# Expert rows added by turns to two tables, with column sums and an empty slot moved

### Which function is being tuned?

```python
def _L0_attn_ref(X, ...):              # X is the normalized input
    Xn = _layernorm(X, gamma, beta)
    Q, K, V = jnp.split(Xn @ W_in + b_in, 3, axis=-1)
    K, V = _rotary(K, ROT_DIM), _rotary(V, ROT_DIM)
    A = jnp.sum(_cos_sim(K) * _cos_sim(V), axis=-2)      # column sums over tokens
    A = 0.5 * A + 0.5
    return (A[:, None, :] * Q) @ W_out + b_out + X
def _L0_ffn_ref(x, ...):               # 2048 tokens, 256 wide; E=16, K=4, CAP=128
    topk_w, topk_i = jax.lax.top_k(softmax(x @ gate_w.T), K)   # weights normalized
    xg = xpad[buf]                     # up to 128 rows for each expert
    mid = silu(xg @ w_gate) * (xg @ w_up)
    eout = (mid @ w_down) * wbuf[..., None]
    y = zeros.at[buf.reshape(-1)].add(eout.reshape(-1, h))[:T]
    shared = (silu(x @ sw_gate) * (x @ sw_up)) @ sw_down
    return y + shared
x = L0_attn_X                          # 2 x 1024 x 256 float32
xn = _layernorm(x)
return x + _L0_attn_ref(xn, ...) + _L0_ffn_ref(xn, ...)
```

### What does the change do?

- The row adds of even experts go to table `ysum_a`, which still starts as x, and those of odd experts to `ysum_b`, which starts as zeros written by one more DMA. An add waits only for the one before it to the same table.
- At the end both tables are read, `ysum_a` when expert 14's rows are in, `ysum_b` when expert 15's are, the second into `vr_all`; VectorE and GpSimd each add both to their groups of tiles.
- `FILL` has its empty slot at 0 in place of 10, so slots 1 to 10 hold the unit that was one slot earlier. In slot 0 ScalarE and VectorE do the expert's SiLU and gating ahead of part of the shared chunk's work. The sums of squares are spread over the slots anew.
- The first column sums are taken in slot 10 in place of 9; the mixing weights of the first batch are formed one slot later too.
- Two more matmuls on constant data stand ahead of the first values, and the last pair of tiles is stored as two.

```diff
@@ -45,17 +45,18 @@
 
 
 
-FILL = (("S", 0, 2), ("D", 0, 0), ("D", 0, 1), ("S", 1, 0), ("S", 1, 1), ("S", 1, 2), ("D", 1, 0), ("D", 1, 1),
-        ("S", 2, 0), ("S", 2, 1), None, ("S", 2, 2), ("D", 2, 0), ("D", 2, 1), ("S", 3, 0), ("S", 3, 1),
+FILL = (None, ("S", 0, 2), ("D", 0, 0), ("D", 0, 1), ("S", 1, 0), ("S", 1, 1), ("S", 1, 2), ("D", 1, 0), ("D", 1, 1),
+        ("S", 2, 0), ("S", 2, 1), ("S", 2, 2), ("D", 2, 0), ("D", 2, 1), ("S", 3, 0), ("S", 3, 1),
         ("S", 3, 2), ("D", 3, 0), ("D", 3, 1))
 
 KEYS = ((), (0,), (1, 2), (3, 4), (5,), (6,), (7,), (8, 9), (10, 11), (12,), (13,), (14,), (15,), (), (), ())
 
-SUMS = {9: 0, 14: 1}
+TOGETHER = {8: 0, 13: 1}
+SUMS = {10: 0, 14: 1}
 
 M_BANK = (7, 4)
 
-SQUARES = ("", "V4 V5 V6 V7", "K4 K5 K6 K7", "V8 V9 V10", "V11 K8 K9", "K10 K11", "V12 V13 V14", "V15 K12 K13", "K14 K15") + ("",) * 7
+SQUARES = ("V1 V2 V3", "K0 K1 K2 K3", "V4 V5 V6 V7", "K4 K5 K6 K7 V8", "V9 V10 V11 K8", "K9 K10 K11", "V12 V13 V14 V15", "K12 K13 K14 K15") + ("",) * 8
 WEIGHTS = {1: 0, 3: 1, 6: 2, 9: 3}
 MIX_BANK = (2, 3, 5, 1, 2, 3, 5, 1, 4, 0, 2, 3, 5, 1, 4, 0)
 
@@ -98,7 +99,8 @@
             return [sem(f"{name}{i}") for i in range(n)]
 
         rows = nc.dram_tensor("rows", (TOKENS + CAP, ROW), F32, kind="Internal").ap()
-        ysum = nc.dram_tensor("ysum", (TOKENS + CAP, D), F32, kind="Internal").ap()
+
+        ysum = [nc.dram_tensor(n, (TOKENS + CAP, D), F32, kind="Internal").ap() for n in ("ysum_a", "ysum_b")]
 
 
         cst, hst = sb("cst", [P, C_ALL]), sb("hst", [P, H_ALL], F16)
@@ -123,11 +125,12 @@
 
 
         x_all = sb("x_all", [P, TILES, D])
-        k_all = yin = x_all
+        k_all = x_all
         xn_all = sb("xn_all", [P, TILES, XW])
         sh = xn_all[:, :, 1:D + 1]
         xt_all = sb("xt_all", [P, TILES, 2, DC, P], F32R)
         vr_all = sb("vr_all", [P, TILES, VR])
+        yin = (x_all, vr_all)
         st6, mv, rr, vv, nm = sb("st6", [P, G, 6]), sb("mv", [P, TILES, 2]), sb("rr", [P, TILES]), sb("vv", [P, TILES]), sb("nm", [P, TILES])
         pw, s2 = sb("pw", [P, TILES, 2]), sb("s2", [P, TILES])
         nrm, wprod, wtok = sb("nrm", [P, TILES, 2]), sb("wprod", [P, TILES]), sb("wtok", [P, TILES])
@@ -209,8 +212,9 @@
             sem(n) for n in ("rank_done", "ra_done", "rb_done", "hot_done", "oat_done", "oat_pool", "table_done"))
         wd_chain, wd_done, tb_chain, spread_done, slot_done, idx_done = (
             sem(n) for n in ("wd_chain", "wd_done", "tb_chain", "spread_done", "slot_done", "idx_done"))
-        xt_e, xgt_done, gu_done, silu_done, mid_done, d_done, eo_done, scat_done = (
-            sem(n) for n in ("xt_e", "xgt_done", "gu_done", "silu_done", "mid_done", "d_done", "eo_done", "scat_done"))
+        xt_e, xgt_done, gu_done, silu_done, mid_done, d_done, eo_done = (
+            sem(n) for n in ("xt_e", "xgt_done", "gu_done", "silu_done", "mid_done", "d_done", "eo_done"))
+        scat_done = sems("scat_done", 2)
         sh_done, sg_done, sm_done, hi_m, lo_m, dn_done, kept = (
             sem(n) for n in ("sh_done", "sg_done", "sm_done", "hi_m", "lo_m", "dn_done", "kept"))
         vsq_done, ksq_done, wp_done, w_done, prod_done, tab_done, acc_done = (
@@ -219,13 +223,13 @@
             sem(n) for n in ("pre_done", "red_done", "acol_done", "aw_done", "m_done", "m_hi", "m_lo"))
         s2_done, att_done, half_done, ot_pool, ot_dve = (
             sem(n) for n in ("s2_done", "att_done", "half_done", "ot_pool", "ot_dve"))
-        y_in, out_sent = sems("y_in", GROUPS), sems("out_sent", 2 * GROUPS)
+        y_in, out_sent = [sems("y_in_a", GROUPS), sems("y_in_b", GROUPS)], sems("out_sent", 2 * GROUPS)
 
         x_v = x.rearrange("b (t p) d -> p (b t) d", p=P)
         x_rows = x.rearrange("b s d -> (b s) d")
         out_v = out.rearrange("b (t p) d -> p (b t) d", p=P)
         rows_v = rows.rearrange("(t p) d -> p t d", p=P)
-        ysum_v = ysum.rearrange("(t p) d -> p t d", p=P)
+        ysum_v = [y.rearrange("(t p) d -> p t d", p=P) for y in ysum]
         w_v = w_in.rearrange("(c p) n -> p c n", p=P)
 
         def unit_bank(n):
@@ -234,6 +238,10 @@
 
         def load_of(t):
             return next(k for k, (a, b) in enumerate(LOADS) if a <= t < b)
+
+        def scattered(e):
+
+            return e % 2, e // 2 + 1
 
         def los_of(t):
 
@@ -281,10 +289,10 @@
             sp.dma_start(gam_b, gam_row.partition_broadcast(P)).then_inc(gr_in, 16)
             sp.dma_start(bet_b, bet_row.partition_broadcast(P)).then_inc(gr_in, 16)
             save_xn(0)
-            sp.dma_start(ysum[0:TOKENS, :], x_rows).then_inc(ysum_set, 16)
+            sp.dma_start(ysum[0][0:TOKENS, :], x_rows).then_inc(ysum_set, 16)
             sp.wait_ge(zero_set, 1)
             sp.dma_start(rows[TOKENS:TOKENS + CAP, :], zero).then_inc(pads_saved, 16)
-            sp.dma_start(ysum[TOKENS:TOKENS + CAP, :], zero[:, 0:D]).then_inc(pads_saved, 16)
+            sp.dma_start(ysum[0][TOKENS:TOKENS + CAP, :], zero[:, 0:D]).then_inc(pads_saved, 16)
             save_xn(1)
             sp.wait_ge(tails_set, 3)
             load_expert(0)
@@ -295,6 +303,7 @@
             save_xn(3)
             load_expert(2)
             load_expert(3)
+            sp.dma_start(ysum_v[1], zero[:, 0:D].unsqueeze(1).to_broadcast([P, TILES + 1, D])).then_inc(pads_saved, 16)
             sp.wait_ge(wd_pool, 1)
             sp.dma_start(rows_v[:, 0:2 * G, D:ROW], wd[:, 0:2 * G, :]).then_inc(wd_saved, 16)
             for g in (2, 3):
@@ -311,18 +320,19 @@
                 load_expert(e)
 
             sp.wait_ge(acc_done, TILES)
-            sp.wait_ge(scat_done, 16 * E)
-            for g in (2, 3, 0, 1):
-                sp.dma_start(yin[:, g * G:(g + 1) * G, :], ysum_v[:, g * G:(g + 1) * G, :]).then_inc(y_in[g], 16)
+            for k, last, order in ((0, E - 2, (2, 3, 0, 1)), (1, E - 1, (2, 3, 0, 1))):
+                sp.wait_ge(scat_done[k], 16 * scattered(last)[1])
+                for g in order:
+                    sp.dma_start(yin[k][:, g * G:(g + 1) * G, 0:D], ysum_v[k][:, g * G:(g + 1) * G, :]).then_inc(y_in[k][g], 16)
 
             for t in range(0, 2 * G, 2):
                 if t < G:
-                    sp.wait_ge(ot_dve, 2)
+                    sp.wait_ge(ot_dve, 4)
                 else:
-                    sp.wait_ge(ot_pool, t + 2)
+                    sp.wait_ge(ot_pool, 2 * G + t + 2)
                 sp.dma_start(out_v[:, t:t + 2, :], sh[:, t:t + 2, :]).then_inc(out_sent[t // 2], 16)
-            for sent in out_sent:
-                sp.wait_ge(sent, 16)
+            for k, sent in enumerate(out_sent):
+                sp.wait_ge(sent, 32 if k == 2 * GROUPS - 1 else 16)
 
         @block.gpsimd
         def _(pool):
@@ -427,11 +437,12 @@
 
             def scatter(e):
 
+                k, n = scattered(e)
                 pool.wait_ge(eo_done, e + 1)
-                if e:
-                    pool.wait_ge(scat_done, 16 * e)
-                nc.gpsimd.indirect_dma_start(out=ysum, out_offset=bass.IndirectOffsetOnAxis(ap=idx[:, e:e + 1], axis=0),
-                                             in_=eo[:, e % G, :], in_offset=None, compute_op=ALU.add).then_inc(scat_done, 16)
+                if n > 1:
+                    pool.wait_ge(scat_done[k], 16 * (n - 1))
+                nc.gpsimd.indirect_dma_start(out=ysum[k], out_offset=bass.IndirectOffsetOnAxis(ap=idx[:, e:e + 1], axis=0),
+                                             in_=eo[:, e % G, :], in_offset=None, compute_op=ALU.add).then_inc(scat_done[k], 16)
 
             def weights(k):
                 a, b = G * k, G * k + G
@@ -442,7 +453,7 @@
                 nc.gpsimd.tensor_tensor(wtok[:, a:b], wprod[:, a:b], expo[:, :, 1], ALU.pow).then_inc(w_done, 1)
 
             pool.wait_ge(xn_saved, 16 * GROUPS)
-            pool.wait_ge(pads_saved, 32)
+            pool.wait_ge(pads_saved, 48)
             pool.wait_ge(ysum_set, 16)
             pool.wait_ge(wd_saved, 48)
             pool.wait_ge(idx_done, 1)
@@ -458,16 +469,22 @@
                     weights(WEIGHTS[e])
             scatter(E - 1)
 
-            def add_y(t):
-                pool.wait_ge(y_in[t // G], 16)
-                nc.gpsimd.tensor_tensor(sh[:, t, :], sh[:, t, :], yin[:, t, :], ALU.add).then_inc(ot_pool, 1)
+            def add_y(k, t):
+                pool.wait_ge(y_in[k][t // G], 16)
+                nc.gpsimd.tensor_tensor(sh[:, t, :], sh[:, t, :], yin[k][:, t, 0:D], ALU.add).then_inc(ot_pool, 1)
 
             pool.wait_ge(kept, 6)
             for t in range(2 * G, 3 * G):
-                add_y(t)
+                add_y(0, t)
+            for t in range(2 * G, 3 * G):
+                pool.wait_ge(ot_pool, t - 2 * G + 1)
+                add_y(1, t)
             pool.wait_ge(half_done, 2 * G)
             for t in range(G, 2 * G):
-                add_y(t)
+                add_y(0, t)
+            for t in range(G, 2 * G):
+                pool.wait_ge(ot_pool, t + G + 1)
+                add_y(1, t)
         @block.scalar
```

(77 more changed lines are left out.)

### Where does the old version spend its time?

One profiled execution on the slowest core, in us unless ns is written; L12 is line 12 of the kernel. 1 busy time (PEld: TensorE's weight loads), 2 busy tenths in 40 slices (PEclk: granted clock), 3 DMA queues, 4 the chain that ended last, 5 costly groups with the idle time before them and its releaser, 6 DMA issues. The chain is left out here.

```text
span 160.2 us, 3089 instructions
## 1 busy us (share of the span) xinstructions
PE 147.9 (92%) x985; PEld 130.6 (82%) x985; DVE 109.1 (68%) x326; ACT 74.9 (47%) x226; POOL 92.8 (58%) x123
## 2 busy tenths in 40 slices
PE   7879869999999999999999999999999999999950
PEld 5567649999896888988889988887899887989950
DVE  0898999678867556978588777954887142493870
ACT  3053546685568976658377544372352254400000
POOL 8678789571437927846855996648623343212460
PEclk9999999999999999999999999999999999999997
DMA  5999989982003567565586656668572202238787
GB/s 155 330 362 341 452 339 354 339 283 34 2 8 104 152 221 171 175 128 107 182 207 152 152 164 149 172 172 212 88 165 33 34 3 33 33 35 286 239 276 249
DMA packets 25523, 28.40 MB, mean 177 GB/s; under 512 B 4258, under 2 KB 24579, under 8 KB 25476
## 3 DMA queue, kind: packets, MB, share of 16 engines
q1 hardware_dynamic: 21058, 22.76, 44.3%
q0 software_dynamic: 3072, 4.33, 16.0%
q10 hardware_dynamic: 1378, 1.12, 2.2%
HBM read 21.51 MB, written 8.79 MB: 189 GB/s over the span
## 5 line engine op out<-in xcount | busy, mean ns | idle before, releaser
L433 POOL DMA_INDIRECT ysum<-eo,idx x16 | 29.3, 1829 | 32.0 <-DMA ysum<-eo,idx 23.8
L245 PE MATMUL bank<-wkvr_s,xt_all 128*128 128x256 f32 (+1 forms) x96 | 29.2, 304 | 2.8 <-DVE xt_all L689 1.1
L247 PE MATMUL bank<-wkvr_s,xt_all 128*128 128x256 f32 (+1 forms) x96 | 27.1, 283 | 0.0
L246 PE MATMUL bank<-wkvr_s,xt_all 128*128 128x256 f32 (+1 forms) x96 | 27.1, 283 | 0.0
L425 POOL DMA_INDIRECT xg<-rows,idx x16 | 19.9, 1246 | 7.7 <-issue 4.3
L1182 PE MATMUL bank<-xgt,wgu 128*128 128x128 f32 (+1 forms) x192 | 23.9, 274 | 0.0
L1182 PEld LDWEIGHTS bank<-xgt,wgu 128*128 128x128 f32 (+1 forms) x192 | 22.5, 187 | 0.2
L245 PEld LDWEIGHTS bank<-wkvr_s,xt_all 128*128 128x128 f32 x96 | 18.1, 188 | 4.7 <-DVE xt_all L695 1.9
L245 PE MATMUL bank<-xt_all,sw_s 128*128 128x512 f32 (+1 forms) x48 | 20.8, 434 | 0.0
L246 PE MATMUL bank<-xt_all,sw_s 128*128 128x512 f32 (+1 forms) x48 | 18.9, 395 | 0.0
L247 PE MATMUL bank<-xt_all,sw_s 128*128 128x512 f32 (+1 forms) x48 | 18.9, 394 | 0.0
(11 more groups left out here) (165 smaller groups left out, 339.3 us busy)
## 6 DMA issues: line engine op xcount, KB each, us to landing
wgu<-in_w_gu SPq DMA_DIRECT2D x16, 368.0 KB, 3.7
rows<-xn_all SPq DMA_DIRECT2D x4, 512.0 KB, 7.6
wdn<-in_w_dn SPq DMA_DIRECT2D x16, 128.0 KB, 3.9
x_all<-ysum SPq DMA_DIRECT2D x4, 512.0 KB, 5.6
x_all<-in_x SPq DMA_DIRECT2D x3, 512.0 KB, 6.0
trg<-in_trig SPq DMA_DIRECT2D x1, 1024.0 KB, 6.3
out<-xn_all ACTq DMA_DIRECT2D x4, 256.0 KB, 3.4
out<-xn_all SPq DMA_DIRECT2D x4, 256.0 KB, 2.9
```

What stands on the lines that cost most here:

```text
L245: nc.tensor.matmul(dst, lt_hi, r_hi, start=start, stop=False)
L246: nc.tensor.matmul(dst, lt_hi, r_lo, start=False, stop=False)
L247: return nc.tensor.matmul(dst, lt_lo, r_hi, start=False, stop=stop)
L433: nc.gpsimd.indirect_dma_start(out=ysum, out_offset=bass.IndirectOffsetOnAxis(ap=idx[:, e:e + 1], axis=0), in_=eo[:, e % G, :], in_offset= ...
```

### What were the times without the change?

| | |
|---|---|
| time, median of 3 runs | 161.55 us (161.42 to 162.07) |
| profiled execution: own time, span | 161.97 us, 160.2 us |
| TensorE busy | 147.9 us (92%) |
| VectorE busy | 109.1 us (68%) |
| ScalarE busy | 74.9 us (47%) |
| GpSimd busy | 92.8 us (58%) |
| TensorE busy, 143 to 150 us and 150 to 155 us | 7.00 us and 4.38 us |
| VectorE busy, same stretches | 3.37 us and 5.00 us |
| DMA rate, 40 to 44 us and 44 to 48 us | 2 GB/s and 8 GB/s |
| share of the span on the chain that ended last | row adds to ysum 12%, reading ysum back 5% |

### Did it help?

Change in run time: +1.2%.

The change made the kernel slower: 164.03 us median (163.53 to 165.04, 10 runs) against 162.09 us for the kernel before in the same comparison; the ratio is 1.0115, with a 95% interval of 1.0077 to 1.0153. 160.7 us was forecast, and the range ended at 162.0 us.

What follows compares the result with a forecast made beforehand. Bounds: TensorE's order of work with VectorE's mixing behind it, ending near 155.1 us, and beside it the row-add chain, whose final GpSimd adds end at 155.6 us. Sum: 161.55 - 0.5 - 0.4 = 160.65, or 160.7 us, range 159.4 to 162.0.

Steps and rivals of the forecast that it cites:

- the chain of row adds comes apart: Row adds up to the table reads: last add near 133.2 us, some 6 us earlier, 0.5 us gain for the last store.
- VectorE and GpSimd have free time ahead of 149 us: End of the kernel: twice the final adds were to fit into both engines' free time before 149 us.
- ending near 155.1 us: VectorE's tail: two table adds and six mixes behind tile 9, still ending near 155.1 us.
- the empty slot at 0: Slot 0: the next expert's products should cover the gating chain, so zero was counted.
- the later column sums: TensorE's waits: later column sums can save 0.2 us of 1.1 us, which mixing moved to slot 13 can give back.
- the zeros for the second table: The DMA that writes the second table's zeros: written while the DMA queues are near idle.
- 0.4 us for earlier stores: Stores at the end: perhaps 0.4 us gained by stores that start earlier and the split last pair together.
- The strongest way to the other side: TensorE waits for SiLU and gating in slot 0 and at column sums, together 2 us, giving 162.7 us; slower 0.16.

### Why was the prediction wrong?

**The main cause.** The kernel got slower because VectorE's work at the end grew: it got two more table adds, only one of which fitted into idle time, and its table adds ran slower beside GpSimd's. The tail of VectorE begins with a `keep` (it adds the shared expert's result for two tiles), and the end of the kernel follows the start of its last six mixes: in all eight kernels profiled, the span ended 7.3 to 7.6 us after that. From the first `keep` of the tail to those mixes it took:

| kernel | first `keep`, last six mixes start | between them | ratio to before |
|---|---|---|---|
| before | 146.69, 152.64 us | 5.95 us | 1 |
| full change | 146.48, 154.89 us | 8.41 us | 1.0115 |
| change, GpSimd's table adds cut to one column | 145.94, 152.99 us | 7.05 us | 1.0027 |
| change, VectorE's adds of the first table cut to one column | 145.96, 153.08 us | 7.12 us | 1.0053 |
| change, both cut | 146.65, 152.84 us | 6.19 us | 0.9941 |

So of the 2.46 us by which the stretch grew, 1.1 us is work that the change gave VectorE there (what is left when GpSimd's adds are short), and 1.36 us is the slowing of VectorE by GpSimd's adds. With both cut the kernel took 162.19 us and nothing of the loss was left (ratio 0.9941, 0.9906 to 0.9977).

**Right: the chain of row adds comes apart.** The forecast had the last add out near 133.2 us in place of 139.3 us; it went out at 132.5 us, and the table reads began at 134.0 us in place of 143.06 us. It was also right that this would uncover VectorE's mixing and not save the 6 us. That was a gain of little worth, since the chain ran beside TensorE and VectorE: before, VectorE's last mix ended at 155.07 us and GpSimd's last add at 155.56 us.

**Wrong, the step that failed: "VectorE and GpSimd have free time ahead of 149 us" for the added adds, so that VectorE goes on "ending near 155.1 us" as before.** The last mix ended at 157.3 us. The free time was there in the sum (VectorE was busy 3.37 of 7 us from 143 to 150 us), but VectorE takes its operations in the order of the program, as its timeline shows, and only one of the two added adds could use it. That one, to tiles 0 to 3, ran between two `keep`s, where VectorE had sat idle for 1.46 us; with GpSimd's adds short it left 0.30 us of that. The add of the first table to tiles 12 to 15 has to follow the last `keep`, which adds to the same tiles and started only at 148.67 us. It ran at 149.38 us, in front of the mix of tile 8. So three table adds stood between the last `keep` and the last six mixes in place of two. Even at the 1.21 us that an add took before, that is 1.2 us more, where the forecast put nothing; 1.1 us was measured with GpSimd's adds short. With both of VectorE's adds of the first table cut to one column, the kernel took 162.91 us.

**Wrong: durations were carried over to a stretch with other neighbours.** An end near 155.1 us also needs each add to take the 1.21 us of the kernel before, where VectorE's adds ran while GpSimd was idle. After, GpSimd had sixteen table adds in place of eight, twelve of them without a break from 145.04 to 156.74 us. VectorE's adds took 1.56 to 1.76 us each beside them, and GpSimd's 1.15 us on average in place of 0.65 us. With GpSimd's adds cut short, VectorE's were back at 1.23 us, and the kernel at 162.54 us. This is the slowing of two engines that read SBUF through a shared port: the Trainium skill, in "SBUF — State Buffer", section "Who interferes with whom", says that a VectorE instruction with two inputs in SBUF contends with a GpSimd instruction that reads SBUF, and that one with at most one such input does not, outside the modes in which VectorE uses two ports. The traces agree: adds with both operands in SBUF went from 1.21 us to 1.56 us or more, while the mixes, whose other operand is in PSUM, took 2.43 us for six in both kernels.

**Right as far as it shows: the moved slots cost nothing, but only with the tables.** The forecast counted zero for the empty slot at 0 and the later column sums. The tables with the old slot order took 163.7 us (ratio 1.0097, 1.0077 to 1.0116), the full change came to 1.0115 with an overlapping interval. But the forecast took the two parts as independent. The moved slots with one table took 164.97 us (ratio 1.0196): GpSimd's token weights stood in its queue behind a row add that waited for the one before, VectorE waited 4.79 us for them, and TensorE 1.8 us for VectorE. The two halves' losses are not to be added.

**Right: the zeros for the second table cost TensorE nothing.** They were issued at 32.85 us and landed 10.1 us later. From 36 to 40 us the DMA queues carried 385 GB/s in place of 34 GB/s, and TensorE was busy for 31.58 us of the 32 us from 28 to 60 us in both kernels.

**Wrong: 0.4 us for earlier stores, and not shown for the split last pair.** The stores started later: SyncE's first at 155.00 us in place of 152.74 us, since it waits for all of VectorE's adds. ScalarE's first went out at 151.83 us in place of 151.62 us. Storing the last pair by one DMA again gave 164.31 us (ratio 1.0093, 1.005 to 1.0136), no difference that shows.

**The strongest way to the other side** was named as new waits of TensorE in slot 0 and at the column sums, 2 us in sum. That way did not come: TensorE's wait for the column sums was 0.3 us in place of 0.2 us, and no wait for SiLU or gating in slot 0 showed; its waits from 50 us on added up to 1.1 us, as before. The kernel got slower by another way, the tail of VectorE, which was full before from 150 to 155 us (5.00 of 5 us) and to which the change gave more work that the forecast did not price. So the sign came out as this rival had it, but not by its mechanism.

**What stays open.** The first `keep` of the tail came anywhere from 145.94 to 147.58 us in the six kernels profiled with two tables, although TensorE's work was nearly the same; why isn't known, and it is the reason for counting the tail from there. Some 0.2 us of the loss lies outside the span: every kernel with two tables took about 2.0 us more than its span, those with one table 1.8 us. Whether the change would pay with the first table's adds placed in VectorE's gap ahead of 146.5 us (1.65 us), or with fewer adds on GpSimd, wasn't tried. The cut-short kernels leave sums out, so they price the work and are no substitutes for it.

### What carries over to other kernels?

Free time of an in-order engine counts only at the point of its queue where the new operation stands; ask what releases the operation in front of it, not how busy the stretch is. When a change frees the transfer chain and pays with more elementwise work at the end, price that work on the engine that ends last, and with the durations it has beside a busy neighbour: here the slowing between adds with two SBUF operands on VectorE and GpSimd made up 1.36 us of the 2.46 us by which VectorE's tail grew. And test the halves of a change before adding their effects: the moved slots alone cost 2.0%, and beside the second table no cost of theirs showed.

### What did the runs show of the hardware?

- An add of 128x1024 float32 with both operands in SBUF takes 1.21 us on VectorE alone and 1.40 to 1.76 us beside GpSimd's adds; a 128x256 add on GpSimd takes 0.62 to 0.74 us alone and up to 1.73 us. Both engines lose. In the full change (line 474; duration min, median, max):

```profile
L474 POOL TENSOR_TENSOR xn_all<-xn_all,x_all x8: 627/679/1729, 138.5 to 151.6; 128x256 f32<-128x256 f32 x8
```

- The two engines took turns, add by add. In the full change, VectorE's add of 149.38 us came 0.55 us before GpSimd's running add ended, and took 0.43 us more than alone. GpSimd's next add, started at 149.90 us, then lasted until 0.6 us after VectorE's add had ended, as long as one of its adds takes alone:

```profile
149.30 0.63 POOL L474 TENSOR_TENSOR xn_all<-xn_all,x_all 128x256 f32<-128x256 f32 x1
149.38 1.64 DVE L1013 TENSOR_TENSOR xn_all<-xn_all,x_all 128x1024 f32<-128x1024 f32 x1
149.90 1.72 POOL L474 TENSOR_TENSOR xn_all<-xn_all,x_all 128x256 f32<-128x256 f32 x1
```

  In the kernel with the tables but the old slots, VectorE's add started 0.32 us before the end of GpSimd's running add, and took 1.40 us, 0.19 us more than alone:

```profile
146.38 0.64 POOL L473 TENSOR_TENSOR xn_all<-xn_all,vr_all 128x256 f32<-128x256 f32 x1
146.70 1.40 DVE L1009 TENSOR_TENSOR xn_all<-xn_all,x_all 128x1024 f32<-128x1024 f32 x1
```

- A store of one tile (128 KB) held ScalarE's queue for 1.25 us, one of two tiles (256 KB) for 0.4 us (start of the first and the last issue behind the durations, which are in ns). The single stores came last and were issued at 157.0 and 158.3 us:

```profile
L673 ACTq DMA_DIRECT2D out<-xn_all x3: 389/408/462, 151.8 to 156.6; - x3
L676 ACTq DMA_DIRECT2D out<-xn_all x2: 1220/1250/1279, 157.0 to 158.3; - x2
```

With the last pair stored by one DMA no earlier end showed (7.5 us from the last six mixes to the end, in place of 7.4 us), so what the longer issue overlaps with is not settled here.
